# Expert layers: eight-pair loops against written-out pairs

## The edit

On TensorE and VectorE all pairs of a layer are written out one after another, and on ScalarE too, with every semaphore target a constant. The order of work between the engines, the buffers and the arithmetic stay as they are. Each packed integer is now loaded once, when the first pair that needs it comes up, and the expert numbers of a pair are taken apart once; before, every loop pass loaded its integers and took the first two pairs apart again. In the last pairs of a narrow layer only the tiles that exist are worked, as before.

```diff
--- before.py
+++ after.py
@@ -662,6 +662,7 @@
 
             (w1h, w1l), (w2h, w2l) = s["w1"], s["w2"]
             pairs = s["pairs"]
+            js_of = lambda t: tuple(range(tiles_of(K, t)))
             pe.wait_ge(*s.at("placed", 3))
             for q, v in weights:
                 pe.wait_ge(q, v)
@@ -680,9 +681,10 @@
                     found.append((pe.snap(e * (FC * P)), pe.snap(e * P) if s["bias"] else None))
                 return found
 
-            def turn(t, c, k, js=(0, 1)):
-
-                pe.wait_ge(gathered[k % BODY], GATHERED[k % BODY][s["index"]] + 32 * (c + k // BODY) + 16 * len(js))
+            def turn(t):
+
+                k, js = t % BODY, js_of(t)
+                pe.wait_ge(gathered[k], GATHERED[k][s["index"]] + 32 * (t // BODY) + 16 * len(js))
                 pe.wait_ge(*s.at("xT", t + 1))
                 if K == 1:
                     for j in js:
@@ -695,9 +697,9 @@
                                                        s["xs"][:, 2 * (k % BODY) + j, P * h:P * h + P], ident_bf[:])
                 last.then_inc(s["turned"], 1)
 
-            def up(t, k, e, js=(0, 1)):
-
-                r = k % 2
+            def up(t, e):
+
+                r, js = t % 2, js_of(t)
                 xT = s["xT_t"][:, r]
                 w1hf, w1lf = (w[:].rearrange("p e f -> p (e f)") for w in (w1h, w1l))
                 pe.wait_ge(*s.at("xT", t + 1 + RING))
@@ -712,10 +714,10 @@
                         last = nc.tensor.matmul(o, wl, xh_t, start=False, stop=True)
                 last.then_inc(s["up"], 1)
 
-            def down(t, k, e, js=(0, 1)):
-
-
-                r = k % 2
+            def down(t, e):
+
+
+                k, r, js = t % BODY, t % 2, js_of(t)
                 y = [bank[5 + r][:, P * j:P * j + P] for j in range(2)]
                 w2hf, w2lf = (w[:].rearrange("p e c n -> p (e c n)") for w in (w2h, w2l))
                 pe.wait_ge(*s.at("y", t + 1))
@@ -734,35 +736,28 @@
                             last = nc.tensor.matmul(y[j], hh[j], wl, start=False, stop=(u == FC - 1 and j == js[-1]))
                 last.then_inc(s["down"], 1)
 
-            loops, rest = pairs // BODY, pairs % BODY
-            assert rest >= 3
-            js_of = lambda t: tuple(range(tiles_of(K, t)))
-            turn(0, 0, 0)
-            turn(1, 0, 1)
-            packs = [packed(0)]
-            up(0, 0, expert(packs, 0))
-            turn(2, 0, 2)
-            up(1, 1, expert(packs, 1))
-            with pe.Fori(0, loops) as c:
-                packs = [packed(PER * c)]
-                e = [expert(packs, 0), expert(packs, 1)]
-                for k in range(BODY):
-                    t = BODY * c + k
-                    turn(t + 3, c, k + 3)
-                    if PER * (k + 3) > BODY * len(packs):
-                        packs.append(packed(PER * c + len(packs)))
-                    e.append(expert(packs, k + 2))
-                    up(t + 2, k + 2, e[k + 2])
-                    down(t, k, e[k])
-            packs = [packed(PER * loops)]
-            e = [expert(packs, k) for k in range(rest)]
-            for k in range(rest):
-                t = BODY * loops + k
-                if k + 3 < rest:
-                    turn(t + 3, loops, k + 3, js_of(t + 3))
-                if k + 2 < rest:
-                    up(t + 2, k + 2, e[k + 2], js_of(t + 2))
-                down(t, k, e[k], js_of(t))
+            packs, experts = [], {}
+
+            def known(t):
+
+                if len(packs) * BODY < PER * (t + 1):
+                    packs.append(packed(len(packs)))
+                experts[t] = expert(packs, t)
+
+            turn(0)
+            turn(1)
+            known(0)
+            up(0, experts[0])
+            known(1)
+            turn(2)
+            up(1, experts[1])
+            for t in range(pairs):
+                if t + 3 < pairs:
+                    turn(t + 3)
+                if t + 2 < pairs:
+                    known(t + 2)
+                    up(t + 2, experts[t + 2])
+                down(t, experts.pop(t))
 
         def moe_scalar(act, s, meanwhile=None, late=()):
             FC = s["FC"]
@@ -805,13 +800,12 @@
                     for k in range(n):
                         biased(BODY * c + k, k, act.snap((pack // E ** k) % E * FC))
 
-                with act.Fori(0, s["pairs"] // BODY) as c:
+                for c in range(s["pairs"] // BODY):
                     eight(c, BODY)
                 eight(s["pairs"] // BODY, s["pairs"] % BODY)
             else:
-                with act.Fori(0, s["pairs"] // 4) as four:
-                    for k in range(4):
-                        plain(4 * four + k, k)
+                for t in range(s["pairs"]):
+                    plain(t, t % 4)
 
         WITHIN, TOTAL = NMAX - 2 * E, NMAX - E
         count_in = srch[:, 8:10].bitcast(BF16)
@@ -1006,9 +1000,10 @@
                 done(nc.vector.tensor_scalar(small[:, 3, :], small[:, 5, :], 0.5, None, ALU.mult))
                 done(nc.vector.scalar_tensor_tensor(small[:, 4, :], small[:, 4, :], 0.5, small[:, 5, :], ALU.mult, ALU.mult))
 
-            def copy_turned(t, k):
+            def copy_turned(t):
+                k = t % BODY
                 dve.wait_ge(*s.at("turned", t + 1))
-                if k >= 2:
+                if t >= 2:
                     dve.wait_ge(*s.at("up", t - 1))
                 if K == 1:
                     xT, ps = s["xT_t"][:, k % 2], bank[7 * (k % 2)][:, 0:W]
@@ -1019,40 +1014,32 @@
                     nc.vector.tensor_copy(s["xT_t"][:, k % 2], bank[7 * (k % 2)][:].bitcast(BF16)[:, 0:2 * W])\
                         .then_inc(s["xT"], 1)
 
-            def low(t, k):
-                r = k % 2
+            def low(t):
+                k, r = t % BODY, t % 2
                 dve.wait_ge(*s.at("act", t + 1 + RING))
                 nc.vector.tensor_tensor(s["hl16"][:, k % 4], s["h32"][:, r], s["hh"][:, k % 4], ALU.subtract)\
                     .then_inc(s["low"], 1)
 
-            def finish(t, c, k):
-
+            def finish(t):
+
+                k, turns = t % BODY, t // YRING
                 dve.wait_ge(*s.at("down", t + 1 + RINGS["down"]))
-                turns = BODY // YRING * c + k // YRING
                 dve.wait_ge(ystored[k % YRING], YSTORED[k % YRING][s["index"]] + 16 * turns)
                 nc.vector.tensor_copy(ysb[:, k % YRING], bank[5 + k % 2][:, 0:W].rearrange("p (j n) -> p j n", j=2))\
                     .then_inc(s["y"], 1)
 
             if early is not None:
                 early(dve)
-            loops, rest = pairs // BODY, pairs % BODY
-            copy_turned(0, 0)
-            copy_turned(1, 1)
-            low(0, 0)
-            copy_turned(2, 2)
-            with dve.Fori(0, loops) as c:
-                for k in range(BODY):
-                    t = BODY * c + k
-                    copy_turned(t + 3, k + 3)
-                    low(t + 1, k + 1)
-                    finish(t, c, k)
-            for k in range(rest):
-                t = BODY * loops + k
-                if k + 3 < rest:
-                    copy_turned(t + 3, k + 3)
-                if k + 1 < rest:
-                    low(t + 1, k + 1)
-                finish(t, loops, k)
+            copy_turned(0)
+            copy_turned(1)
+            low(0)
+            copy_turned(2)
+            for t in range(pairs):
+                if t + 3 < pairs:
+                    copy_turned(t + 3)
+                if t + 1 < pairs:
+                    low(t + 1)
+                finish(t)
             if late is not None:
                 late(dve)
 
```

## The computation

```python
def _L0_ffn_ref(x, Wg, W1, W2):            # D=128, F=256, E=8
    ...
    probs = jax.nn.softmax(xt @ Wg, axis=-1)
    pT = probs.T
    _, top_idx = jax.lax.top_k(pT, cap)    # cap = T // E
    ...
    for e in range(E):
        gate = jnp.where(tok2exp == e, weights, 0.0)
        h = jax.nn.gelu(xt @ W1[e], approximate=False) @ W2[e]
        out = out + gate[:, None] * h

def _L1_ffn_ref(x, Wr, W1, b1, W2, b2):    # D=128, H=512, E=8, K=2
    probs = jax.nn.softmax(jnp.einsum('bsd,ed->bse', x, Wr), axis=-1)
    topv, topi = jax.lax.top_k(probs, K)
    ...
    # for each expert: h = gelu(x @ w1 + b1), y = h @ w2 + b2, added with its gate

x = x + 0.5 * _L0_ffn_ref(_layernorm(x), ...)
x = x + _L0_attn_ref(_layernorm(x), ...)
x = x + 0.5 * _L0_ffn_ref(_layernorm(x), ...)
x = x + 0.5 * _L1_ffn_ref(_layernorm(x), ...)
x = x + _L1_attn_ref(_layernorm(x), ...)
x = x + 0.5 * _L1_ffn_ref(_layernorm(x), ...)
```

## The kernel as it stood

| | us |
|---|---|
| median of three executions (lowest, highest) | 1056.74 (1056.01, 1058.04) |
| profiled execution | 1113.4 |
| TensorE busy in it | 659.5 (59%) |
| VectorE busy | 720.6 (65%) |
| ScalarE busy | 514.6 (46%) |
| GpSimd busy | 525.3 (47%) |
| first gather to last store of the second narrow layer | 369.7 to 446.1 |
| the same of the two wide layers | 528.2 to 675.1, 880.5 to 1026.4 |

### Its profile

How to read it: one execution, slowest core, us unless ns; L and a number is a source line. 1 busy time by engine, 2 the same in 40 slices (tenths; PEclk the granted TensorE clock), 3 DMA queues, 4 the chain that set the end, 5 groups by cost and what they waited for, 6 DMA issues and landing times.

```text
span 1113.4 us, 20509 instructions
## 1 busy us (share of the span) xinstructions
PE 659.5 (59%) x5968; PEld 532.5 (48%) x5969; DVE 720.6 (65%) x2251; ACT 514.6 (46%) x1100; POOL 525.3 (47%) x562
## 2 busy tenths in 40 slices
PE   7015862489830488254599991487874589997000
PEld 7013641278820355253488881144554478886000
DVE  7884575889978355469265564499988645554222
ACT  3611333767450033053387881376773068785000
POOL 0006646487100462651666666545312266661775
PEclk9999985699855599555799996689795589999555
DMA  9502321000020133121133341111101023343222
GB/s 292 163 0 48 86 62 46 23 4 2 1 76 0 34 80 73 46 71 38 49 83 78 82 66 49 39 29 34 37 20 39 17 60 83 78 79 57 73 80 71
DMA packets 82165, 65.33 MB, mean 59 GB/s; under 512 B 10650, under 2 KB 73754, under 8 KB 82098
## 3 DMA queue, kind: packets, MB, share of 16 engines
q0 software_dynamic: 13728, 28.02, 11.7%
q1 hardware_dynamic: 68370, 36.49, 11.3%
HBM read 38.52 MB, written 25.95 MB: 58 GB/s over the span
## 4 chain that ended last, share of the span: by engine, by line
PE 34%; DVE 15%; POOL 9%; issue 9%; ACT 3%; another core or an unknown queue 3%; DMA 2%; POOLq 0%; ACTq 0%; DVEq 0%
POOL rt L1175 9%; PE bank L710 4%; PE bank L731 4%; PE bank L712 4%; PE bank L711 3%; PE bank L734 3%; PE bank L732 3%; DVE rt L902 2%; PE bank L694 2%; PE bank L473 1%; PE bank L1709 1%; PE bank L1673 1%; POOL turned L1154 1%; PE bank L725 1%
## 5 line engine op out<-in xcount | busy, mean ns | idle before, releaser
L1154 POOL DMA_INDIRECT turned<-xrows_moe,token x234 | 243.4, 1040 | 335.9 <-DVE token L995 211.5
L1175 POOL DMA_INDIRECT rt<-y_moe,slot_i x192 | 186.0, 969 | 148.1 <-DMA y_moe<-arena 57.3
L795 ACT ACTIVATE turned<-bank,b1T 128x256 f32<-128x256 f32 x312 | 122.1, 474 | 74.2 <-PE bank L712 56.5
L1025 DVE TENSOR_TENSOR turned<-turned 128x1024 bf16<-128x1024 f32 (+1 forms) x118 | 124.3, 1053 | 36.7 <-ACT turned L799 28.8
L731 PE MATMUL bank<-w2h,turned 128*128 x780 | 140.2, 222 | 6.4 <-issue 3.9
L710 PE MATMUL bank<-rt,w1h 128*128 128x256 bf16 (+1 forms) x468 | 126.7, 271 | 24.8 <-issue 9.9
L732 PE MATMUL bank<-w2h,turned 128*128 x780 | 140.0, 222 | 0.1
L1033 DVE COPY arena<-bank 128x256 f32<-128x256 f32 x118 | 50.0, 424 | 123.3 <-remote 79.2
L711 PE MATMUL bank<-rt,w1h 128*128 128x256 bf16 (+1 forms) x468 | 125.9, 269 | 0.3 <-issue 0.3
L712 PE MATMUL bank<-rt,w1l 128*128 128x256 bf16 (+1 forms) x468 | 125.7, 269 | 0.0
L1073 DVE SCALAR_TENSOR_TENSOR x<-rt,small,x 128x128 f32<-128x128 f32 x192 | 63.2, 349 | 95.5 <-DMA rt<-y_moe,slot_i 89.2
(11 more groups left out here) (307 smaller groups left out, 1668.0 us busy)
## 6 DMA issues: line engine op xcount, KB each, us to landing
y_moe<-arena SPq DMA_DIRECT2D x118, 128.0 KB
xrows_moe<-xn SPq DMA_DIRECT2D x8, 512.0 KB
turned<-xrows_moe,token POOLq DMA_INDIRECT x234
rt<-y_moe,slot_i POOLq DMA_INDIRECT x192
x<-in_x SPq DMA_DIRECT2D x4, 512.0 KB, 5.9
arena<-in_w SPq DMA_DIRECT2D x1, 2048.0 KB, 10.9
xn<-in_w SPq DMA_DIRECT2D x8, 256.0 KB, 4.5
xrows_moe<-arena SPq DMA_DIRECT2D x4, 512.0 KB
```

Source lines behind the costliest of these rows:

```text
L795: last = nc.scalar.activation(s["h32"][:, k % 2, o], bank[1 + 2 * (k % 2) + u // 2][:, W * (u % 2):W * (u % 2) + W], ACT.Gelu, bias=b1T[:, ...
L1025: nc.vector.tensor_tensor(s["hl16"][:, k % 4], s["h32"][:, r], s["hh"][:, k % 4], ALU.subtract)\
L1154: nc.gpsimd.indirect_dma_start(out=s["xs"][:, 2 * (t % BODY) + j], out_offset=None, in_=s["xdram"], in_offset=bass.IndirectOffsetOnAxis(ap ...
L1175: nc.gpsimd.indirect_dma_start(out=ytok[:, at % TOK], out_offset=None, in_=s["ydram"], in_offset=bass.IndirectOffsetOnAxis(ap=slot_i[:, k, ...
```

## Expected

TensorE was taken to bound the wide layers' pairs, with GpSimd's gathers capping the narrow layers. Savings of 13 us at block starts and 8 us of idle time sum to 21 us, 1056.7 to about 1036 us, range 1014 to 1056.

## Measured

Faster: a run takes 1.7% less time than it did.

The time went from 1056.38 us to 1038.55 us (medians of four executions of each). The ratio is 0.9832, with a 95% interval of 0.9814 to 0.9851, so the change saves 17.7 us of 1056.4.

The account below looks back on a forecast made before the run.

Parts of the forecast that it names:

- The start of the blocks: Block starts: getting loop bodies going costs 5 us per narrow layer, 1.5 us per wide one, 13 us together.
- TensorE's unexplained idle time: Before turning and `up`: of 15 us unexplained TensorE idle time, 8 us are loop ends and register work that go.
- VectorE and ScalarE: In the layers' loops: both engines save issue work too, but TensorE covers it, so no gain was counted.
- The cap by GpSimd's gathers: In the narrow layers: untouched gathers set a limit, so the saving can't grow much beyond 40 us.
- The strongest way to the other side: Stops are instruction fetching; straight code adds 1.4 us for each eight of 118 pairs, about 1070 us; slower, chance 0.12.

## Review

### Why the sum held and two of its steps did not

**The main cause.** The change saves 17.7 us (1056.4 to 1038.6) mainly because TensorE's sequencer, on whose queue the profile has the branches, the loads into registers and the register arithmetic, has less to do at the ends of loop passes. Written out on TensorE alone, the kernel gained 10.0 us, and its four blocks of pairs, from first store to last, were as short as after the whole change. Written out on VectorE and ScalarE alone it gained 1.7 us and the blocks stayed long. The first profile of the kernel before was disturbed (1113.4 us, where the timed executions took 1056.4 us). In a second one, 1055.8 us long and meant by "before" from here on, the sequencer's rows of the branch (L746) and of the loading of the packed integer (L671) are, as counts and ns (min, median, max):

```profile
L746 PEldq COMPARE_BRANCH  x12: 79/221/243, 119.9 to 945.8; - x12
...
L671 PEldq FUSED_REGOPS  x52: 42/151/165, 91.7 to 946.3; - x52
L671 PEldq TENSOR_LOAD <-pair_e x36: 297/308/487, 91.2 to 945.9; - x36
```

After the change there are 20 loads and no branch:

```profile
L672 PEldq TENSOR_LOAD <-pair_e x20: 297/306/496, 91.6 to 919.8; - x20
```

At the end of a wide pass the branch took 0.22 us, the load right behind it 0.30 us and its unpacking 0.16 us, with the arithmetic for the wait behind that. The matmuls already handed on cover some of this. A load alone, put back at every eighth pair, left the wide pair at 2.99 us (3.10 us at most), and so did an empty loop of two passes (3.11 us at most); the whole pass end made three pairs 3.13, 3.34 and about 3.25 us. In the narrow layer a pair is only 2.49 us and less is covered: the load alone made it 3.20 us, the branch alone 3.26 us, the whole pass end 3.93 us. So the narrow blocks became 4.8 and 5.4 us shorter (52.10 to 47.29 us and 51.84 to 46.47 us) and the wide ones 2.6 and 2.4 us (115.41 to 112.80 us and 115.05 to 112.68 us), though the wide ones have twice as many pairs and passes.

In a wide block the pass ends are all of the gain. In a narrow block they are most of it: the three pairs at the end of the first pass give back 2.4 us, the one behind the last pass 0.9 to 1.0 us, and the rest is spread over the start and the inside of the passes. The load alone cost the two narrow blocks 2.2 and 2.8 us and the empty loop alone 1.1 and 1.7 us, together 3.3 and 4.5 us of the 4.8 and 5.4 us. The two were not put back together, and the arithmetic for semaphore targets was not put back alone, so what each of the three costs in a whole pass end is not shown.

The clock is not behind the narrow gain: with TensorE's loops it fell to 1.2 GHz for short stretches inside some narrow blocks, but with only the wide layers written out a narrow block with two such falls took 52.17 us and the other, with none, 52.09 us.

**The start of the blocks (predicted: 13 us).** This step was wrong. It read waits of 7.33 and 8.87 us at the start of a narrow block, and 1.40 and 3.18 us of a wide one, as the cost of entering the loops. The profile they came from took 1113.4 us where the timed executions took 1056.4 us, and that difference was known. In a second profile of the same kernel, 1055.8 us long, three of those waits were 1.26, 0.89 and 0.22 us, and the one of 1.40 us was not there. Three of the four could not have been the cost of entering a loop even as they were read. ScalarE's loops begin with pair 0, which it had worked when it stopped for 8.87 and 3.18 us before pair 1. And the wait of 1.40 us stood before VectorE's copy of pair 2, which comes ahead of the loop. From its first turning to its first store, a narrow block is 0.8 and 0.7 us faster after the change (12.52 to 11.76 us, 12.36 to 11.65 us) and a wide one 0.4 us (14.46 to 14.08 us, 14.73 to 14.29 us), 2.3 us in place of 13. A cause of the stops was not found; they were not the loops'.

**TensorE's unexplained idle time (predicted: 8 us).** The mechanism, loop ends and register work, was right and the size was not: the four blocks give back 15.2 us between the second profile before and the one after. The idle time that the term was taken from, "issue" before the turning of the wide layers and before `up`, fell by only 3.3 us between those profiles (6.5 to 5.2 us and 7.4 to 5.4 us). It sums only idle time that the profile can't put down to anything. It leaves out the turning of the narrow layers, and what shows as a longer distance between busy matmuls. In a wide block the distance from one turning to the next, set against 2.99 us inside a pass, has all of it. The two misses had opposite signs, so it is luck that the forecast of 1036 us came close to the measured 1038.6 us.

**VectorE and ScalarE (predicted: covered by TensorE).** Borne out: 1.7 us with them alone.

**The cap by GpSimd's gathers (predicted: they bound the narrow layers, so no more than about 40 us can be saved).** Not reached, so the 40 us was not tested. In the second narrow layer GpSimd never waits for TensorE between its gathers, before or after. The last gather and the last turning of that layer, before and after:

```profile
406.80 0.94 POOL L1154 DMA_INDIRECT turned<-xrows_moe,token  x1 [0.30 <-issue]
...
417.74 0.30 PE L689 MATMUL bank<-consts,turned 128*128 128x128 f32 x1 [0.80 <-issue]
```

```profile
401.75 0.94 POOL L1141 DMA_INDIRECT turned<-xrows_moe,token  x1 [0.30 <-issue]
...
408.03 0.30 PE L691 MATMUL bank<-consts,turned 128*128 128x128 f32 x1
```

TensorE's last turning began 10.9 us behind the start of the last gather before and 6.3 us behind it after. At the start of the block a turning begins 2.7 us behind its second gather, so at most 3.6 us of the 6.3 us are left for TensorE to give back before the gathers bound this layer. They match what it still loads: each of the four loads in the block makes a pair about 0.7 us longer (3.13 to 3.73 us where the others take about 2.5 us). GpSimd's share of the chain went from 10% to 20% without more work, which fits a TensorE that is closer behind the gathers.

**The strongest way to the other side (more straight code, more stops for instructions; 1070 us).** It did not come. The page's line of the larger instruction queue shows that more code was fetched, before and after:

```profile
q8 instruction: 33, 0.54, 0.2%
```

```profile
q8 instruction: 56, 0.92, 0.4%
```

0.38 MB more were fetched by this queue, and the wide pairs all stayed within 0.04 us of 2.99 us, apart from the last one and those at the start. The Trainium skill, "Runtime: NRT & Kernel Launch", section "Instruction fetch mechanics", says that the sequencer fetches the next block while it runs the current one, so that a long straight kernel mostly hides its fetching; the trace agrees. The same section warns that a taken branch to a place outside what is held forces a fetch before execution goes on. Before the change this queue fetched nothing from 539.7 to 620.7 us, which is all but the first of the passes of the first wide block, so the branches there went back to what was held. They took 0.22 us, and no such stop is seen.

**What stays open.** TensorE alone (10.0 us) and the other two alone (1.7 us) leave 6 us of the 17.7 us, with intervals of about 2 us on each. The blocks' lengths show no place for it. The profiles show clock: with TensorE alone written out, the clock fell back to 1.2 GHz for about 3.4 us at the start of both wide blocks, and the pair there took 7.02 us where it took 4.70 us after the change. The same fall stands at the start of one wide block with only the narrow layers written out, and of one with only VectorE and ScalarE written out. The four executions with TensorE alone had a mean granted clock of 0.804 to 0.808, the four after the change 0.807 to 0.811. Within one kernel, too, the time goes with the clock: of the four executions with the load put back, two took 1041.7 and 1042.8 us at 0.814 and 0.816, and two 1046.8 and 1047.7 us at 0.808 and 0.806.

In the attention layer between the wide layers, which the change does not touch, 4.6 us differ with the granted clock (0.79 and 0.74 against 0.83 and 0.77). From the last store of the first wide layer to the first turning of the second it is 201.3 us before and 197.0 us after. With only VectorE and ScalarE written out it was 198.0 us, in one profile, though that kernel gained 1.7 us in all, so most of this difference can come without TensorE's loops being gone. Whether the change brings the better clock or these profiles merely met it was not settled.

### To carry to other kernels

When a profiled execution is longer than the timed ones by more than they scatter, take no cost from single long waits in it; profile it again, or look for the waits that repeat in every block. To price a hardware loop, measure the distance between like instructions inside a pass and across its end: only the sequencer's work that its queued work doesn't cover costs time, so the end of a pass with a taken branch was worth 0.7 to 0.9 us in a wide block and 2.4 us in a narrow one. Write out first the engine that is nearest to its own issue limit; here the other engines' loops were almost free. Then look at the loads that are left: in the narrow layers each still makes a pair 0.7 us longer.

### What the runs showed of the hardware

- One profile of an unchanged kernel was 5% longer (1113.4 against 1055.8 us). VectorE and ScalarE stood together for 7 to 9 us at the start of a block, and pairs were 3.25 to 3.5 us apart where the second profile mostly has 2.99 us. The page's span beside the timed median tells of it.
- In the kernel before, a taken branch of TensorE's sequencer took about 0.22 us and one that falls through 0.08 us; a load of one integer from SBUF into a register took 0.31 us and its unpacking 0.15 us.
- At the start of a wide block the granted clock rose to 2.4 GHz, fell back to 1.2 GHz and rose again in some profiles, and only rose in others. With the fall, the pair it met took 2.3 us longer (7.02 against 4.70 us). In two profiles it fell behind the last turning of a wide block, and the block was 2.3 to 2.4 us longer (115.14 and 115.16 against 112.80 us).
- A load of one integer made a narrow pair of TensorE, 26 matmuls in 2.5 us, about 0.7 us longer, and left a wide pair, 42 matmuls in 2.99 us, as it was (3.10 us at most).
